# Two graph layers on eight cores: a third score buffer, one bank of value sums, and a mask written into PSUM by ScalarE

### What is the reference?

```python
def _L0_gnn_ref(h, adj, W, a):            # N, D, H, F = 4096, 512, 8, 64
    hp = jnp.einsum('nd,hdf->hnf', h, W)
    e = jax.nn.leaky_relu(f_src[:, :, None] + f_dst[:, None, :], 0.2)
    att = jax.nn.softmax(jnp.where(adj[None] > 0, e, NEG_FILL), axis=-1)
    return jax.nn.elu(einsum('hij,hjf->hif', att, hp))      # heads joined

def _L1_gnn_ref(x1, x2, v, adj):          # 8 heads of 64
    scores = jnp.einsum('hnd,hmd->hnm', q, k)               # q scaled by 1/8
    attn = jax.nn.softmax(jnp.where(adj > 0, scores, NEG_FILL), axis=-1)
    return jnp.einsum('hnm,hmd->hnd', attn, vv)             # heads joined

x = _layernorm(x + _L0_gnn_ref(x, adj, W, a))
x = _layernorm(x + _L1_gnn_ref(x, x2, v, adj))
```

### What was edited?

Scores take three PSUM buffers of two banks in place of two, and a group's scores wait for the exponential three groups back, not two. The value sums go from two banks to one; so that they fit, the fourth row block's sums overlap its two parts, with one 129-column product made two (65 and 64 columns). Queries are turned in two halves into a smaller place that shares a bank with the key norms. TensorE masks every second group (60 of 128, where it was 89). ScalarE masks 35 groups: ahead of the scores it writes the mask value or zero into the score buffer (`seed`, 1024 elements on each partition), onto which the score products accumulate. VectorE masks 33, where it was 39. ScalarE's pass that built the third of the complement masks is gone, two low parts of values are made later, and 16 warming products are added before the first scores.

```diff
-        mT = sb("mT", [P, 2, GROUPS // 4, 3, IB], F8)
+        mT = sb("mT", [P, 2, GROUPS // 2, IB], F8)
...
-        psS = [bank[:, 2 * i : 2 * i + 2, :].rearrange("p b n -> p (b n)") for i in range(2)]
-        psO = bank[:, 4:6, 0 : 2 * VW]
-        psQ = bank[:, 6, :].bitcast(F16).rearrange("p (k n) -> p k n", k=2)
-        psK = [bank[:, 7, 2 * NT * i : 2 * NT * (i + 1)].rearrange("p (t k) -> p t k", t=NT) for i in range(2)]
-        psM = (bank[:, 7, 4 * NT :], bank[:, 6, :])
+        SCORES = 3
+        psS = [bank[:, 2 * i : 2 * i + 2, :].rearrange("p b n -> p (b n)") for i in range(SCORES)]
+        WIDE = SUB - 1
+        psO = bank[:, 6, 0 : WIDE * (F1 + F) + F1]
+        psQ = bank[:, 7, 0 : IB // 2].bitcast(F16)
+        psQ_first = [bank[:, 4 + k, 0 : IB // 2].bitcast(F16) for k in range(2)]
+        psK = bank[:, 7, IB // 2 : IB // 2 + 2 * NT].rearrange("p (t k) -> p t k", t=NT)
+        psM = (bank[:, 7, IB // 2 + 2 * NT :], bank[:, 7, IB // 2 + 2 * NT :])
...
-        def mask_on_pe(G):
-
-            return G % 4 in (0, 2) or G % 4 == 3 and not (H - 2) * GROUPS <= G < AG - 4
+        def masker(G):
+
+            if G == 1:
+                return "DVE"
+            kinds = ("PE", "ACT", "PE", "DVE", "PE", "ACT", "PE", "DVE")
+            if (H - 2) * GROUPS <= G < AG - 4:
+                kinds = ("PE", "ACT", "DVE", "ACT", "PE", "ACT", "PE", "DVE")
+            return kinds[G % 8]
 
         def masked_before(G):
-            return sum(not mask_on_pe(m) for m in range(G))
+            return sum(masker(m) == "DVE" for m in range(G))
+
+        def seeded_before(G):
+            return sum(masker(m) == "ACT" for m in range(G))
 
         def edges(g):
 
             return adjT[:].rearrange("p (k g) n -> p k g n", k=2)[:, :, g, :]
 
         def no_edges(g):
-            return mT[:, :, g // 4, (0, 0, 1, 2)[g % 4], :]
+            return mT[:, :, g // 2, :]
...
-                    need(pe, k_max, c - 1)
+                    need(pe, k_max, c)
+                    if c:
+                        pe.wait_ge(qn_chain, 8)
+                        pe.wait_ge(qT_ready, 4 * c)
                     for t in range(PT):
                         last = nc.tensor.matmul(
-                            psK[c % 2][:, i * PT + t, :], ksq[:, i % 2, t * P : (t + 1) * P], of_head[:], start=True, stop=True
+                            psK[:, i * PT + t, :], ksq[:, i % 2, t * P : (t + 1) * P], of_head[:], start=True, stop=True
                         )
                     last.then_inc(k_norm, 1)
 
-                def turn_queries(h):
+                def turn_queries(h, k):
 
                     pe.wait_ge(q_lo, h // 2 + 1)
                     if h:
-                        pe.wait_ge(qT_ready, h)
-                        pe.wait_ge(qn_chain, 8)
-                    for k in range(2):
-                        for r in range(SUB):
-                            last = nc.tensor.transpose(
-                                psQ[:, k, r * P : (r + 1) * P], qq[:, r, h % 2, k : k + 2, :].rearrange("p k f -> p (k f)"), ident16[:]
-                            )
+                        pe.wait_ge(qT_ready, 2 * h + k)
+                        pe.wait_ge(k_max, h // 2 + 1)
+                    elif k == 0:
+                        pe.wait_ge(x1_first, SUB)
+                    for r in range(SUB):
+                        last = nc.tensor.transpose(
+                            (psQ if h else psQ_first[k])[:, r * P : (r + 1) * P],
+                            qq[:, r, h % 2, k : k + 2, :].rearrange("p k f -> p (k f)"), ident16[:],
+                        )
                     last.then_inc(q_ps, 1)
...
-                        pe.wait_ge(qT_ready, h + 1)
+                        pe.wait_ge(qT_ready, 2 * h + 2)
                         pe.wait_ge(kT_in, (h // 2 + 1) * 8 * 16)
-                    need(pe, e_ready, G - 1)
-                    if G in (0, 2):
-
-                        pe.wait_ge(mT_made, 1 + G // 2)
-                    if G == 3:
-                        pe.wait_ge(mT_last, 1)
+                    need(pe, e_ready, G + 1 - SCORES)
+                    if G == 0:
+
+                        pe.wait_ge(mT_made, 2)
+                    if masker(G) == "ACT":
+                        pe.wait_ge(seeded, seeded_before(G + 1))
+                    fresh = masker(G) != "ACT"
+                    mine = masker(G) == "PE"
 
                     for k in range(2):
                         jt = g + k * GROUPS
                         rows = slice(k * F, (k + 1) * F)
                         nc.tensor.matmul(
-                            psS[G % 2][:, k * IB : (k + 1) * IB], keys[rows, jt * P : (jt + 1) * P], qT[rows, h % 2, k, :], start=True, stop=False
+                            psS[G % SCORES][:, k * IB : (k + 1) * IB], keys[rows, jt * P : (jt + 1) * P], qT[rows, h % 2, k, :],
+                            start=fresh, stop=False, skip_group_check=not fresh,
                         )
 
                     for k in range(2):
                         jt = g + k * GROUPS
-                        dst = psS[G % 2][:, k * IB : (k + 1) * IB]
+                        dst = psS[G % SCORES][:, k * IB : (k + 1) * IB]
                         last = nc.tensor.matmul(
-                            dst, keys[:, jt * P : (jt + 1) * P], qT[:, h % 2, 1 - k, :], start=False, stop=not mask_on_pe(G)
+                            dst, keys[:, jt * P : (jt + 1) * P], qT[:, h % 2, 1 - k, :], start=False, stop=not mine, skip_group_check=not fresh
                         )
-                        if mask_on_pe(G):
+                        if mine:
                             last = nc.tensor.matmul(dst, maskI[:], no_edges(g)[:, k, :], start=False, stop=True)
                     last.then_inc(s_ready, 1)
...
-                            to = r % 2 * VW
-                            nc.tensor.matmul(
-                                psO[:, r // 2, to : to + F1 + F], Ehi[:, G % RING, rows], vals[:, 0 : F1 + F],
-                                start=(g == 0 and k == 0 and r % 2 == 0), stop=(g == GROUPS - 1), skip_group_check=True,
-                            )
+                            to = r * (F1 + F)
+                            parts = ((0, F1 + F),) if r < WIDE else ((0, F1), (F1, F1 + F))
+                            for first, end in parts:
+                                nc.tensor.matmul(
+                                    psO[:, to : to + end - first], Ehi[:, G % RING, rows], vals[:, first:end],
+                                    start=(g == 0 and k == 0 and r == 0), stop=(g == GROUPS - 1), skip_group_check=True,
+                                )
                             last = nc.tensor.matmul(
-                                psO[:, r // 2, to : to + F1], plo[:, G % RING, rows], vals[:, 0:F1],
+                                psO[:, to : to + F1], plo[:, G % RING, rows], vals[:, 0:F1],
                                 start=False, stop=(g == GROUPS - 1), skip_group_check=True,
                             )
                     last.then_inc(pv_done, 1)
...
-                turn_queries(0)
+                turn_queries(0, 0)
+                turn_queries(0, 1)
+                warm(16)
                 scores(0)
                 scores(1)
                 for G in range(AG + 1):
@@ -747,17 +772,20 @@
                     if G > 0:
                         weigh(G - 1)
                     c, s = G // (2 * GROUPS) + 1, G % (2 * GROUPS)
+                    if s in (0, 2) and G < AG:
+                        if G == 0:
+
+                            pe.wait_ge(qn_chain, 4)
+                        turn_queries(2 * c - 1, s // 2)
                     if G == 4:
                         turn_norms(1)
-                    if G == 6:
+                    if G == 5:
                         turn_norms_back(1)
-                    if s == 8 and G < AG:
-                        turn_queries(2 * c - 1)
                     if c < PAIRS:
                         if s in (5, 7, 9, 11):
                             key_norms(c, (s - 5) // 2)
-                        if s == 24:
-                            turn_queries(2 * c)
+                        if s in (24, 26):
+                            turn_queries(2 * c, (s - 24) // 2)
...
-                def query_copy(h):
-                    act.wait_ge(q_ps, h + 1)
-                    act.activation(qT[:, h % 2], psQ, ACT.Copy).then_inc(qT_ready, 1)
+                def query_copy(h, k):
+                    act.wait_ge(q_ps, 2 * h + k + 1)
+                    act.activation(qT[:, h % 2, k], psQ if h else psQ_first[k], ACT.Copy).then_inc(qT_ready, 1)
+
+                def seed(G):
+
+                    act.wait_ge(e_ready, G + 1 - SCORES)
+                    act.activation(
+                        psS[G % SCORES].rearrange("p (k n) -> p k n", k=2), edges(G % GROUPS), ACT.Copy, scale=-MASKED / EDGE, bias=MASKED
+                    ).then_inc(seeded, 1)
 
```

(73 more changed lines are left out.)

### What did one profiled run look like?

The page is one execution under the profiler, slowest core; times in us unless marked ns, Lnnn a source line. Parts: engine busy times, 40 slices in busy tenths (PEclk is TensorE's granted clock), DMA queues, the critical chain, the costliest instruction groups (busy, mean ns, idle before and its releaser), DMA issues.

```text
span 569.3 us, 19258 instructions; the slowest of 8 cores (563.5 to 569.3 us)
## 1 busy us (share of the span) xinstructions
PE 493.2 (87%) x7916; PEld 377.9 (66%) x7916; DVE 493.2 (87%) x605; ACT 403.8 (71%) x507; POOL 48.2 (8%) x46
## 2 busy tenths in 40 slices
PE   0899989999997887778448899999999999999991
PEld 0778879999997877777333565656556665656551
DVE  1674778899999999999558999879997999899996
ACT  2675766989788789878517777689866976666650
POOL 2000000000000000000000005110410104120200
PEclk9889999999999998888858899999999999999997
DMA  7999830000006400006500564701692061000002
GB/s 214 316 306 241 260 108 22 3 22 3 21 3 208 112 22 21 3 3 150 157 2 1 150 145 104 207 3 33 120 248 60 1 147 13 2 2 1 2 1 75
DMA packets 33269, 50.01 MB, mean 88 GB/s; under 512 B 1944, under 2 KB 19864, under 8 KB 32672
## 3 DMA queue, kind: packets, MB, share of 16 engines
q1 hardware_dynamic: 33184, 48.79, 32.1%
HBM read 39.33 MB, written 1.07 MB: 71 GB/s over the span
## 4 chain that ended last, share of the span: by engine, by line
PE 50%; DVE 19%; issue 13%; DMA 8%; ACT 6%; SPq 2%; DVEq 1%; POOLq 0%; POOL 0%; ACTq 0%
PE bank L593 11%; PE bank L661 9%; PE bank L679 8%; PE bank L654 6%; PE bank L575 5%; PE bank L665 5%; DMA mask_space<-in_xT 5%; PE bank L683 4%; DVE mask_space L1000 4%; DMA X<-in_adjT 4%; DVE mask_space L1173 3%; DVE mask_space L1014 2%; ACT mask_space L870 2%; DVE mask_space L1007 2%; DVE mask_space L1166 1%
## 5 line engine op out<-in xcount | busy, mean ns | idle before, releaser
L870 ACT ACTIVATE mask_space<-bank,shift 128x1024 f32<-128x1024 f32 x128 | 142.6, 1119 | 58.3 <-PE bank L665 44.3
L593 PE MATMUL bank<-mask_space 128*128 128x65 f16 x4096 | 144.5, 198 | 29.4 <-issue 13.9
L1173 DVE TENSOR_TENSOR mask_space<-mask_space 128x1024 f16<-128x1024 f32 x128 | 153.0, 1229 | 16.2 <-ACT mask_space L870 10.4
L593 PEld LDWEIGHTS bank<-mask_space 128*128 128x128 fp8e4 x4096 | 140.8, 101 | 32.8 <-issue 32.1
L798 ACT ACTIVATE mask_space<-src_space,dst_up 128x512 fp8e4<-128x512 f32 x200 | 126.5, 708 | 3.8 <-DVE dst_neg L978 3.8
L679 PE MATMUL bank<-x_hi_space,mask_space 128*128 128x129 f16 x1024 | 106.6, 221 | 6.8 <-DVE mask_space L1173 6.2
L679 PEld LDWEIGHTS bank<-x_hi_space,mask_space 128*128 128x128 bf16 x1024 | 92.0, 98 | 29.2 <-issue 17.8
L683 PE MATMUL bank<-x_hi_space,mask_space 128*128 128x65 f16 x1024 | 103.2, 193 | 0.0
L683 PEld LDWEIGHTS bank<-x_hi_space,mask_space 128*128 128x128 f16 x1024 | 90.7, 98 | 11.7 <-issue 0.3
L575 PE MATMUL bank<-w_space,x_hi_space 128*128 128x272 f16 (+1 forms) x512 | 91.1, 283 | 2.5 <-DVE w_space L1194 2.2
L575 PE MATMUL bank<-w_space,x_lo_space 128*128 128x272 f16 (+1 forms) x256 | 72.4, 283 | 0.0
(11 more groups left out here) (122 smaller groups left out, 480.8 us busy)
## 6 DMA issues: line engine op xcount, KB each, us to landing
mask_space<-in_xT SPq DMA_DIRECT2D x8, 1024.0 KB, 11.2
hp_space<-in_x2T SPq DMA_DIRECT2D x4, 2048.0 KB, 13.4
hp_space<-in_v SPq DMA_DIRECT2D x4, 2048.0 KB, 16.0
X<-in_adjT SPq DMA_DIRECT2D x4, 1024.0 KB, 7.5
mask_space<-in_adjT SPq DMA_DIRECT2D x4, 1024.0 KB, 7.9
x_lo_space<-x_lo_space SPq DMA_DIRECT2D x16, 256.0 KB, 4.8
mask_space<-x_lo_space SPq DMA_DIRECT2D x16, 256.0 KB, 4.8
src_space<-src_scratch SPq DMA_DIRECT2D x8, 256.0 KB, 3.1
```

The costliest lines, as they stand in the source:

```text
L593: last = nc.tensor.matmul(psU[h % 2][:, k, r * F1 : (r + 1) * F1], mask[k][:, n % MASKS, t * IB + r * P : t * IB + (r + 1) * P], uw[:, n / ...
L870: act.activation(E[:, G % RING, :], psS[G % 2], ACT.Exp, bias=shift[:, h : h + 1], scale=SCALE).then_inc(e_ready, 1)
L1173: nc.vector.tensor_tensor(plo[:, G % RING, :], E[:, G % RING, :], Ehi[:, G % RING, :], ALU.subtract).then_inc(plo_done, 1)
```

### How long did it take before?

| | |
|---|---|
| median of three runs | 575.23 us |
| profiled execution's own time | 570.92 us |
| its span (slowest core) | 569.3 us (cores 563.5 to 569.3) |
| TensorE busy | 493.2 us, 87% |
| VectorE busy | 493.2 us, 87% |
| ScalarE busy | 403.8 us, 71% |
| chain that ended last | TensorE 50%, VectorE 19%, issue 13%, DMA 8%, ScalarE 6% |

### Faster or slower?

New time over old: 1.037, so slower.

The kernel became slower: 597.2 us median of four runs (593.1 to 598.3). The ratio to the kernel before is 1.037, 95% interval 1.033 to 1.042, about 21.5 us. It rests on the runs in which no die of the chip showed a lower clock than the other, which for the kernel before are those at 574.4 and 575.2 us of four with a median of 581.7 us.

What follows compares the result with a forecast made beforehand. It took TensorE, busy 48.5 to 49.3 us of 50 in the attention, as the bound: 575 - 10 (TensorE's relief) + 3 (seeds) + 1 (VectorE) = 569, less about 2 us of waits, 567 us, range 559 to 577.

Steps and rivals of the forecast that it cites:

- TensorE is the engine to relieve, and a mask costs it 0.43 us: In the attention, TensorE is busy 48.5 to 49.3 us of 50; 29 masks fewer at 0.43 us take away 12.5 us.
- The split value product costs about 2 us: In the attention's value products on TensorE, the split adds about 0.01 us a product, 256 of them, some 2 us.
- Two seeds in each preparing stretch lengthen it by 2 us, and the third buffer hides half: Where ScalarE prepares keys, three times for about nine groups, two seeds add some 2 us, perhaps half hidden: 3 us lost.
- VectorE's 1 us: VectorE, busy 45 to 47 us of 50 in the attention, can follow by only a few per cent: another 1 us.
- the 2 us of waits that the third buffer removes: In the attention, the third score buffer removes small waits, about 2 us off the sum.
- the work ahead of the attention that cancels: Around a serial stretch, the deleted mask pass and the warming products about cancel.
- The strongest way to the slower side: ScalarE becomes the limit through the preparing stretches, each seed paid in full and delaying scores on TensorE: 588 us.
- The chance of 8% for slower by over 2%: Whole kernel: chance 0.08 of slower by over 2%, beside 0.65 within 2% and 0.27 faster by over 2%.

### Why was the prediction wrong?

**The measured outcome and its main cause.** The change made the kernel 3.7% slower (interval 3.3 to 4.2%). The largest part comes from its smallest edit: VectorE makes the last two low parts of the first pair's values (a pair is two heads, 32 groups) at groups 6 and 8, not 2 and 4. The next pair's values load into the same buffer, so their load went out 26.6 us after the first exponential in place of 13.2 us, and ScalarE stood 6.7 to 10.0 us on the eight cores ahead of their first copy, with the next exponentials behind that copy in its program. With the two low parts back at groups 2 and 4 the ratio fell from 1.037 to 1.016, some 12 us; the move alone, put into the kernel before, cost 1.3%, 7 us. The second part is the seeds, the passes of ScalarE that write the mask: with the values early, leaving the seeds out and masking those groups on TensorE took the ratio from 1.016 to 1.006. The last 0.6% is what the third buffer, the single bank of sums and the halved queries cost together, with the six more TensorE masks that the kernel without seeds has; they were not tried one by one.

**TensorE is the engine to relieve, and a mask costs it 0.43 us.** The use made of that price did not hold. The prediction read TensorE's 49 busy us of 50, took it as the limit throughout and credited all 29 removed masks, 12.5 us. Only the last pair, where ScalarE and VectorE prepare nothing, became shorter: 54.6 us in place of 58.4. The 5 masks that it lost on TensorE come to 2.2 us by that price, so 3.8 us is more than they explain; VectorE also had 7 masks fewer there, of 1.28 us each, and the two were not separated. Each of the three pairs before it had 8 fewer TensorE masks, 3.4 us by that price, and became 5 us longer or more. In these pairs TensorE was not alone at the limit. These are the first three steps of eight groups of the second pair in the kernel before, core 1 (window, its length, busy us and instructions of PE, PEld, DVE, ACT, POOL, then granted clock, DMA share, GB/s):

```profile
365.78:382.24 16.46, 16.13 (x195) 9.99 (x192) 12.65 (x13) 14.40 (x16) 2.70 (x3) 1.00 0.02 4
382.24:397.61 15.37, 15.37 (x195) 9.87 (x194) 15.37 (x16) 13.14 (x14) 0.00 (x0) 1.00 0.26 56
397.61:413.14 15.53, 15.15 (x169) 8.86 (x166) 15.31 (x14) 11.91 (x13) 7.62 (x3) 1.00 0.40 87
```

In the first of them ScalarE had no gap from the third group on, and in the other two VectorE was as full as TensorE (15.37 and 15.31 us), so taking work from TensorE could give little.

**The split value product costs about 2 us.** Right, and if anything less. A fully masked group took 1.99 us from score product to score product before and takes 2.00 us after, on TensorE's timeline of the changed kernel, core 0; a hundredth of a microsecond in each of 128 groups is about 1 us:

```profile
560.43 0.39 PE L674 MATMUL bank<-w_space,mask_space 64*128 64x512 f16 x2
...
561.80 0.22 PE L702 MATMUL bank<-x_hi_space,mask_space 128*128 128x129 f16 x1
561.86 0.19 PE L706 MATMUL bank<-x_hi_space,mask_space 128*128 128x65 f16 x1
561.89 0.23 PE L702 MATMUL bank<-x_hi_space,mask_space 128*128 128x65 f16 x2
561.95 0.19 PE L706 MATMUL bank<-x_hi_space,mask_space 128*128 128x65 f16 x1
561.98 0.22 PE L702 MATMUL bank<-x_hi_space,mask_space 128*128 128x129 f16 x1
...
562.43 0.39 PE L674 MATMUL bank<-w_space,mask_space 64*128 64x512 f16 x2
```

The pair of products that holds the two halves (561.89 to 561.98) takes 0.09 us, as the pair without a split does (561.80 to 561.89). By that, the second weight load of the split product costs nothing that these starts resolve. The Trainium skill, page "TensorE: Matmul & The Clock Gate", section "Step-by-step: what each phase is for", says that a weight load is pulled ahead of matmuls in flight; the trace agrees.

**Two seeds in each preparing stretch lengthen it by 2 us, and the third buffer hides half.** The place was right and the size too small: 3 us forecast. A seed there costs 1.18 us (the next exponential starts 3.12 us after the last, not 1.94), and three of them fall to a pair's first dozen groups, so the nine of three pairs come to 10.6 us, of which little was hidden. Taking out those nine seeds (TensorE masks the nine groups), the values early in both kernels, shortened the span from first to last exponential by 6 to 8 us: from 260.4 us to 252.5 us on the shortest core of each, from 263.9 us to 257.9 us on the longest. A third score buffer lets TensorE run further ahead, but ScalarE was the engine without time there, and a deeper buffer in front of it gives it none. The Trainium skill, page "ScalarE: Activation LUTs", section "Step-by-step: what each stage is for", says that ScalarE writes faster to PSUM than to SBUF. The rows fit it weakly: a seed is recorded with 1.03 us and a key pass of the same 1024 elements into SBUF with 1.04 to 1.07 us. What counts is the slot, and it is a full one.

**The moved low parts had no term in the sum.** This is the step that failed most. The prediction does not name them; they are made later, the products that use them come much later still, and on that side the move is harmless. What was not followed is the other end: who waits for the source buffer to come free. The chain is low part, buffer free, load issued, load landed some 13 us later, copy on ScalarE, exponentials.

**VectorE's 1 us, the 2 us of waits that the third buffer removes, and the work ahead of the attention that cancels.** None of these small terms was measured by itself. The credit for the waits is not to be seen: with the seeds left out and the low parts early, third buffer in place, the kernel was still 0.6% slower than the one before.

**The strongest way to the slower side.** It was named as ScalarE becoming the limit in the preparing stretches, at 588 us. That mechanism is real: with the value parts back at their old groups and all else of the change kept, the kernel took 586.8 us. That the two numbers lie so close is partly luck, as the 588 us was not added up from terms. The late load, which nobody had priced, came on top of it. The chance of 8% for slower by over 2% rested on a sum that gave TensorE's relief in full.

### What carries over to other kernels?

When a pass is moved later, ask what it releases as well as what it produces: follow its source buffer to the load that refills it, and that load to the first engine that stands for it in order. When the busiest engine is at 98% and two others are at 64 to 95%, look at each stretch by itself; a pass moved to the engine with the best average is paid in full in the stretch where that engine has no gap, here 1.18 us each. Put such passes where its timeline shows idle time between instructions: with 9 of 35 taken out of the full stretch, the second and third pair were, on core 4, within 0.7 us of what they took with no seeds at all.

### What did the runs show of the hardware that was not expected?

A wait on one engine came back as a lower clock on another. These are windows of the changed kernel, core 1, around ScalarE's wait of 9.8 us for the late load (window, its length, busy us and instructions of PE, PEld, DVE, ACT, POOL, then granted clock, DMA share, GB/s):

```profile
335.00:340.00 5.00, 3.72 (x50) 2.08 (x49) 5.00 (x5) 0.60 (x1) 0.00 (x0) 1.00 1.08 285
340.00:345.00 5.00, 1.95 (x32) 1.31 (x29) 0.50 (x1) 0.00 (x0) 0.00 (x0) 1.00 1.14 257
345.00:350.00 5.00, 2.40 (x8) 0.90 (x9) 2.37 (x3) 4.51 (x5) 0.00 (x0) 0.60 1.04 223
350.00:355.00 5.00, 4.91 (x47) 2.82 (x44) 4.59 (x5) 4.52 (x5) 0.00 (x0) 0.71 0.36 76
355.00:360.00 5.00, 4.59 (x66) 3.07 (x66) 5.00 (x5) 3.63 (x6) 0.82 (x1) 1.00 0.26 17
```

TensorE did less and less (3.72, then 1.95 us of 5) at the full granted clock of 2.4 GHz; when work came back the mean granted clock was 0.60 and then 0.71, so much of those 10 us ran at 1.2 GHz, and only then 1.00 again. The lower clock did not add much to the wait: the eight groups that hold it took 26.0 us on core 1, and 15.9 us on core 1 with the low parts back at groups 2 and 4, a difference of 10.1 us for a wait of 9.8 us.

On core 0, the slowest, the value products also stood 5.6 us with no releaser that the profile shows, until 367.38 us, during the load of the next keys (waits of that core, 340 to 386 us):

```profile
PE bank L674 <- ACT mask_space L905: 5.9, 1, 5.9
PE bank L702 <- issue: 5.6, 1, 5.6
```

Core 4 had one of 4.2 us, the other six cores none. From first to last exponential cores 0 and 4 took 278.4 and 275.8 us, 8 and 5 us more than the next. The other kernels point to what it waited for. Besides the data, the DMA engines bring in instructions, in packets of 16 KB on a queue of their own (q8 in the profile). On core 0 the keys were loading from 350.8 us on; there was no such packet between 337.7 and 365.2 us, and then one:

```profile
q8 instruction: 1, 0.02, 3.0%
```

This is the window 365 to 367 us; the packet ended at 366.15 us and TensorE went on 1.2 us later. All twelve TensorE waits of over 1.5 us of this kind that the profiles of the seven kernels hold in the attention ended 1.2 to 1.7 us after such a packet, which came 16 to 29 us after the one before it (the median is 9.9 us), and all six intervals of over 24 us ended in such a wait. That fits a TensorE that had run out of instructions because their packets came late among those of a large load. No experiment tested it. It also fits the time with the low parts moved back falling by some 12 us while ScalarE's waits were 6.7 to 10.0 us: the slowest core then lost such a wait as well, as in that kernel no core had one of over 1.5 us.
